# Cross-attention in 64-token chunks: turned squares by ScalarE copy and transfer, one store a block

**Profiler page.** How to read it: one execution, slowest core, us unless ns; L and a number is a source line. 1 busy time by engine, 2 the same in 40 slices (tenths; PEclk the granted TensorE clock), 3 DMA queues, 4 the chain that set the end, 5 groups by cost and what they waited for, 6 DMA issues and landing times.

```text
span 2205.5 us, 96354 instructions
## 1 busy us (share of the span) xinstructions
PE 2031.7 (92%) x42504; PEld 1652.8 (75%) x42504; DVE 1697.9 (77%) x2053; ACT 1277.6 (58%) x1921; POOL 1553.7 (70%) x1062
## 2 busy tenths in 40 slices
PE   7999999999999999999999999999999999999994
PEld 6787777777777777777777777777777777778773
DVE  5787877777778777777777778777777777878774
ACT  4565555665566655566555656555665556656553
POOL 4776776767667767677776777766776767767663
PEclk9999999999999999999999999999999999999996
DMA  5666666666666666676676666666666676676665
GB/s 160 156 175 190 195 191 200 177 180 188 198 186 190 189 187 182 193 197 187 181 193 185 196 188 185 186 192 186 190 188 187 182 200 195 188 195 180 194 170 156
DMA packets 294111, 410.05 MB, mean 186 GB/s; under 512 B 47424, under 2 KB 113216, under 8 KB 293696
## 3 DMA queue, kind: packets, MB, share of 16 engines
q1 hardware_dynamic: 293696, 403.89, 65.4%
HBM read 168.82 MB, written 67.11 MB: 107 GB/s over the span
## 4 chain that ended last, share of the span: by engine, by line
PE 40%; SPq 33%; DMA 7%; POOL 7%; issue 6%; DVE 5%; ACT 1%; POOLq 0%; ACTq 0%; DVEq 0%
SPq L246 26%; PE proj_bank L291 16%; PE proj_bank L345 8%; PE proj_bank L323 7%; PE o_bank L392 5%; PE score_bank L368 4%; DMA prob_t<-squares 4%; DMA mask_all<-mask 3%; POOL prob L527 3%; SPq L220 2%; SPq L231 2%; DVE squares L625 2%; POOL neg_rows L557 1%; PE score_bank L361 1%; POOL y L544 1%
## 5 line engine op out<-in xcount | busy, mean ns | idle before, releaser
L527 POOL TENSOR_TENSOR prob<-prob,recip 128x1024 f32<-128x1024 f32 x256 | 487.2, 1903 | 355.4 <-DVE recip L617 348.1
L602 DVE TENSOR_REDUCE row_max<-score_bank 128x16 f32<-128x1024 f32 x256 | 313.3, 1224 | 316.7 <-PE score_bank L368 307.3
L435 ACT ACTIVATE prob<-prob 128x1024 f32<-128x1024 f32 x256 | 271.2, 1059 | 323.0 <-DVE prob L606 323.0
L625 DVE STREAM_TRANSPOSE squares<-prob 128x1024 f32<-128x1024 f32 x256 | 316.9, 1238 | 108.3 <-DMA prob_t<-squares 105.9
L557 POOL TENSOR_SCALAR neg_rows<-mask_all 128x512 bf16<-128x512 f32 x128 | 246.1, 1923 | 198.2 <-DMA mask_all<-mask 198.1
L291 PE MATMUL proj_bank<-ctx_hi,w_hi 128*128 128x512 f32 x1024 | 351.3, 424 | 9.0 <-POOL ctx_lo L534 4.3
L534 POOL TENSOR_TENSOR ctx_lo<-ctx_raw,ctx_hi 128x512 fp32r<-128x512 f32 x256 | 330.0, 1289 | 38.6 <-ACT ctx_hi L427 38.0
L544 POOL TENSOR_TENSOR y<-y,x_raw 128x512 f32<-128x512 f32 x256 | 323.8, 1286 | 7.5 <-DVE y L645 7.5
L291 PE MATMUL proj_bank<-ctx_hi,w_lo 128*128 128x512 f32 x1024 | 323.1, 397 | 0.4 <-issue 0.4
L392 PEld LDWEIGHTS o_bank<-prob_t,v_f 64*32 64x32 f32 x8192 | 183.1, 106 | 184.3 <-issue 183.7
L291 PE MATMUL proj_bank<-ctx_lo,w_hi 128*128 128x512 f32 x1024 | 320.2, 394 | 0.1
(11 more groups left out here) (43 smaller groups left out, 3666.7 us busy)
## 6 DMA issues: line engine op xcount, KB each, us to landing
prob_t<-squares SPq DMA_DIRECT2D x2048, 64.0 KB
ctx_raw<-ctx SPq DMA_DIRECT2D x128, 512.0 KB, 6.2
x_raw<-x SPq DMA_DIRECT2D x128, 512.0 KB
out<-y SPq DMA_DIRECT2D x256, 256.0 KB, 4.7
mask_all<-mask SPq DMA_DIRECT2D x128, 256.0 KB, 4.1
v_x<-v_f SPq DMA_DIRECT2D x256, 128.0 KB
y<-w_in_t SPq DMA_DIRECT2D x1, 768.0 KB, 4.5
y<-w_out_t SPq DMA_DIRECT2D x1, 256.0 KB, 4.6
```

Source lines behind the costliest of these rows:

```text
L527: pool.tensor_tensor(part, part, slots(recip[:, u % 2, :]), ALU.mult).then_inc(norm_done, 1)
L602: dve.tensor_reduce(row_max[:, :].rearrange("p (r c) -> p r c", c=CPU), rows, AX_X, ALU.max).then_inc(max_done, 1)
L625: dve.transpose(squares[:, u % 2, :, :, :], prob[:, u % 2, :, :, :].rearrange("p r c (b j) -> p b (r c) j", j=SQ)).then_inc(turned, 1)
```

**Timings so far.**

| What | Value |
|---|---|
| time, median of three executions | 2195.8 us |
| profiled execution: its own time / its span | 2207.34 us / 2205.5 us |
| TensorE (PE) busy | 2031.7 us, 92% |
| VectorE (DVE) busy | 1697.9 us, 77% |
| GpSimd (POOL) busy | 1553.7 us, 70% |
| ScalarE (ACT) busy | 1277.6 us, 58% |
| DMA queue q1, share of 16 engines | 65.4%, 403.89 MB |
| chain that ended last, by engine | PE 40%; SP queue 33%; DMA 7%; POOL 7%; issue 6%; DVE 5% |
| PE busy in 0 to 100 us / 2100 to 2206 us | 84.95 us / 74.06 us |
| mean granted TensorE clock | 0.98 |

**Reference program.**

```python
def _chunk_attn(q, k, v, masks, W_in, b_in, W_out, b_out):      # q = k = v = ctx_4096
    N, C, T = q.shape
    H, Dh = (NUM_HEADS, C // NUM_HEADS)
    nc = T // CHUNK
    Wq, Wk, Wv = jnp.split(W_in, 3, axis=0)
    bq, bk, bv = jnp.split(b_in, 3, axis=0)

    def proj(t, W, b):
        t = t.transpose(0, 2, 1) @ W.T + b
        return t.reshape(N, nc, CHUNK, H, Dh)
    ...
    scores = jnp.einsum('bnqhd,bnkhd->bnhqk', qh, kh) * scale
    km = masks[:, 0, :].reshape(N, nc, CHUNK)
    scores = scores + jnp.where(km[:, :, None, None, :] > 0, 0.0, NEG)
    attn = jax.nn.softmax(scores, axis=-1)
    out = jnp.einsum('bnhqk,bnkhd->bnqhd', attn, vh).reshape(N, T, C)
    out = out @ W_out.T + b_out
    return out.transpose(0, 2, 1) * masks

out = _chunk_attn(ctx, ctx, ctx, mask, ...) + x
mu = jnp.mean(out, axis=2, keepdims=True)
var = jnp.mean(jnp.square(out - mu), axis=2, keepdims=True)
return (out - mu) * jax.lax.rsqrt(var + EPS)
```

**Change tried.** In each unit ScalarE now copies the whole of `squares` into `prob_t` on the same partitions, once VectorE has turned them; the transfers then write the four pieces whose squares change partitions, over what the copy put there. The diagonal pieces are no longer transferred, so a unit has four transfers in place of eight. The SyncE queue waits for the copy where it waited for the turn. Separately, the two stores of a block (one per half of the channels) become one store, issued when both halves are normalised.

```diff
             def store(n):
 ...
-                for f in range(HALVES):
-                    sp.wait_ge(z_done, 2 * n + f + 1)
-                    sp.dma_start(out[bass.ds(batch, 1), f * P:(f + 1) * P, j * BLOCK:(j + 1) * BLOCK].rearrange(
-                        "b p t -> (b p) t"), y[:, batch % 2, f, j, :]).then_inc(out_stored[batch % 2][j][f], 16)
+                sp.wait_ge(z_done, 2 * n + 2)
+                sp.dma_start(out[bass.ds(batch, 1), :, j * BLOCK:(j + 1) * BLOCK].rearrange(
+                    "b (f p) t -> p (b f) t", p=P), y[:, batch % 2, :, j, :]).then_inc(out_stored[batch % 2][j], 16)
 ...
             def move_probs(B, u):
 ...
-                sp.wait_ge(turned, count(B, UNITS, u + 1))
-                wait(sp, pv_done, count(B, UNITS, u - 1))
+                sp.wait_ge(squares_copied, count(B, UNITS, u + 1))
                 for f in range(HALVES):
                     for a in range(2):
-                        for b in range(2):
-                            source = slice(f * CHUNK + a * SQ, f * CHUNK + (a + 1) * SQ)
-                            target = slice(f * CHUNK + b * SQ, f * CHUNK + (b + 1) * SQ)
-                            sp.dma_start(prob_t[target, u % 2, a, :, :],
-                                         squares[source, u % 2, b, :, :]).then_inc(moved[u], 16)
+                        b = 1 - a
+                        source = slice(f * CHUNK + a * SQ, f * CHUNK + (a + 1) * SQ)
+                        target = slice(f * CHUNK + b * SQ, f * CHUNK + (b + 1) * SQ)
+                        sp.dma_start(prob_t[target, u % 2, a, :, :],
+                                     squares[source, u % 2, b, :, :]).then_inc(moved[u], 16)
 ...
+            def copy_squares(B, u):                       # ScalarE
+                if not unit_there(B, u):
+                    return
+                act.wait_ge(turned, count(B, UNITS, u + 1))
+                wait(act, pv_done, count(B, UNITS, u - 1))
+                act.activation(prob_t[:, u % 2, :, :, :].rearrange("p a n q -> p (a n q)"),
+                               squares[:, u % 2, :, :, :].rearrange("p b n q -> p (b n q)"),
+                               ACT.Copy).then_inc(squares_copied, 1)
 ...
                     normalise(done, 1)
+                    copy_squares(B, u)
                     for f in range(HALVES):
                         if h == 0:
                             values(B, j + 1, f)
```

More of the change, by code:

```diff
@@ L106, in attention_kernel @@
         x_loaded = [sem(f"x_loaded{j}") for j in range(2)]
-        out_stored = [[[sem(f"out_stored{i}{j}{f}") for f in range(HALVES)] for j in range(BLOCKS)] for i in range(2)]
+        out_stored = [[sem(f"out_stored{i}{j}") for j in range(BLOCKS)] for i in range(2)]
         pool_const = sem("pool_const")
@@ L132, in attention_kernel @@
         turned = sem("turned")
+        squares_copied = sem("squares_copied")
         moved = [sem(f"moved{u}") for u in range(UNITS)]
@@ L274, in _ @@
                 for j in range(BLOCKS):
-                    for f in range(HALVES):
-                        sp.wait_ge(out_stored[i][j][f], 16 * BATCHES // 2)
+                    sp.wait_ge(out_stored[i][j], 16 * BATCHES // 2)
         @block.tensor
@@ L384, in probs_times_v @@
                     pe.wait_ge(o_f_done, n + 1)
-                pe.wait_ge(moved[u % UNITS], 128 * (n // BLOCKS + 1))
+                pe.wait_ge(moved[u % UNITS], 64 * (n // BLOCKS + 1))
                 for c in range(CPU):
@@ L623, in turn @@
                 if unit_there(B, u - 2):
-                    dve.wait_ge(moved[(u - 2) % UNITS], 128 * (B + (u - 2) // UNITS + 1))
+                    dve.wait_ge(moved[(u - 2) % UNITS], 64 * (B + (u - 2) // UNITS + 1))
                 dve.transpose(squares[:, u % 2, :, :, :], prob[:, u % 2, :, :, :].rearrange(
@@ L643, in output @@
                 batch, j = B + m // BLOCKS, m % BLOCKS
-                wait(dve, out_stored[batch % 2][j][f], 16 * (batch // 2))
+                wait(dve, out_stored[batch % 2][j], 16 * (batch // 2))
                 dve.scalar_tensor_tensor(out=y[:, batch % 2, f, j, :], in0=proj_bank[:, f, :],
```

**Estimate beforehand.** The prediction took SyncE's queue as the bound, passing to TensorE: 128 x 15.51 = 1985 us plus 15 + 32 us idle gives 2032 us; between that and 2106 us it expected 2070 us, 8 times in 10 within 2035 to 2125 us.

**After the run.** New time over old: 0.934, so faster.

The changed kernel takes 2053.3 us, the median of four executions (2049.26 to 2056.41), against 2197.97 us for the kernel before in the same comparison. The ratio is 0.934, with a 95% interval from 0.9319 to 0.9362. The profiled execution took 2053.5 us, with a span of 2051.7 us. That of the kernel before took 2207.34 us, some 9 us more than the median, so the two spans differ by 153.8 us and the medians by 144.7 us.

The account below looks back on a forecast made before the run.

Parts of the forecast that it names:

- the queue of SyncE: Steady state: it issues without a pause, filling almost all of the 17 us a pair of units takes; TensorE close behind.
- What leaves the queue: SyncE queue: four moves, about 2.8 us a unit, and perhaps half the store's issue go, some 6 us a pair.
- How late the squares come: From turn to place: latency falls, since four issues and a copy are shorter than eight issues; no size given.
- What the copy costs: ScalarE: one 128x1024 copy a unit at 1059 ns, 271 us in all; may hold evictions by 0.7 us or so.
- the forecast sum of 1549 us: ScalarE's busy time: 1277.6 us before plus 271 us of copies, staying below TensorE.
- The rival: ScalarE's copy waits for VectorE's turn, holds evictions TensorE needs, all 271 us land on TensorE: 2303 us; slower 0.04.
- The forecast's floor: TensorE as bound over the whole kernel: 128 x 15.51 = 1985 us plus head and tail idle, 15 + 32 us: 2032 us.
- The step that missed: Between 2032 and 2106 us, 2070 us expected, some waits on VectorE, GpSimd and the mask staying.
- The forecast's other bound, 2106 us: TensorE: only its direct wait of 90 us for the moved squares is taken off, giving 2106 us.

**Why the prediction was right.**

**What bounded the kernel before.** The prediction took the queue of SyncE, which issues all transfers one after the other, for the limit and TensorE for the next one. That held, and it is the main cause: cutting the moves per unit from eight to four took the queue out of the chain (33% to 0%), and four tiny transfers of 4 KB put back in each unit, with 1/16 of the bytes that had gone, raised the time from 2053 to 2143 us. Carrying all the old bytes in four moves a unit left it at 2060 us. These two are single executions, far apart beside the 7 us between the four executions of the changed kernel. So it was in the main the number of issues, at a median of 0.59 us each whether 4 or 64 KB, and not the bytes. What stays open is some 31 us: with the two stores merged and eight full moves a unit, as many transfers as with the four tiny ones added, the kernel took 2174 and not 2143 us.

The Trainium skill's page "Perfetto Trace Analysis", section What "DMA-bound" means, lists an issuing sequencer solid with DMA slices as a limit of its own and says that the slices are descriptor generation, not data movement. The trace before agrees that the queue was solid: 80 us of waits in 2205.5 us. The same section of the Trainium skill goes on that large descriptors are what matters there. The runs here differ: a move with 128 bytes a partition held the queue 592 ns in the median, one with 2048 bytes 591 ns, so fewer transfers were what mattered. The Trainium skill's page "DMA: Bandwidth & Descriptors", section "Issuing engines are not separate DMA queues", calls the time to initiate a transfer usually small beside the transfer. For one move of the squares after the change it is about a quarter (0.59 us of issue, 2.5 us from issue to landing), yet with 2948 issues in one queue before, their sum of 2008 us was the limit.

**What leaves the queue.** The prediction took off some 2.8 us a unit for the moves and half a store; a unit's moves took 5.34 to 5.84 us and now take 2.97 us. Over the whole trace the issues of the queue fell from 2008 to 1202 us, which is 6.3 us a pair of units (one block), where about 6 us were forecast. The prediction counted the merged store into the relief, and rightly gave it no time of its own: with two stores a block and only the squares changed the kernel took 2056.56 us, against 2053.3 us. With the merged store alone it took 2173.61 us.

**How late the squares come.** The prediction let the way from VectorE's turn to the squares' place shorten because four issues and a copy take less time than eight issues, which by its own figures saves some 1.7 us. It shortened far more: in the traces the median from the end of a turn to the end of the unit's last issue fell from 12.1 to 4.5 us. Before, the first move of a unit was issued 6.3 us after the turn, because the queue was behind; after, it is issued 1.8 us after it, with the copy in between.

**What the copy costs.** 271 us of ScalarE were forecast and 270.5 us measured. ScalarE's busy time came to 1487 us rather than the forecast sum of 1549 us, since activations that stand back to back overlap in the trace by about 0.1 us (one starts at 1006.46 us while the one before it, begun at 1005.75 us, runs 0.81 us). The rival, in which the copy holds evictions that TensorE needs and costs up to 2303 us, did not come about. Some evictions do start later now: one in ten of the values' starts over 1.0 us after its last matmul, where nine in ten started within 0.1 us before. They no longer find ScalarE idle and waiting for them, as its waits for the projections of values and queries show, the first two lines from before and the others from after (us in total, times, longest):

```profile
ACT q_f L457 <- PE proj_bank L291: 159.6, 213, 2.3
ACT v_f L474 <- PE proj_bank L323: 137.2, 195, 0.9
...
ACT q_f L466 <- PE proj_bank L291: 38.4, 69, 1.0
...
ACT v_f L483 <- PE proj_bank L323: 22.8, 71, 1.0
```

But TensorE waited for one of these evictions only once, for 0.8 us.

**The sum.** The forecast's floor was 128 pairs of units at 15.51 us of TensorE, 1985 us, and 47 us in which TensorE idles in head and tail: 2032 us. A pair measures 15.48 us in the chain after the change, and TensorE idles 42 us in head and tail (15.7 + 26.7). Its busy time is 1999.4 us, 14 us more than the pairs were reckoned at, and its whole idle time 52.3 us: 2051.7 us.

**The step that missed** is the last one, that some waits on VectorE, GpSimd and the mask would stay; it put 38 us on the floor to come to 2070 us. The measured span lies 20 us above the floor: TensorE is busy 14 us more than reckoned, idles 5 us less in head and tail, and only about 10 us of idle are left between them, 0.7 us of it from 600 to 1100 us. So the waits that were to stay cost 10 us and not 38 us. The wait for the mask was no limit of its own but the late queue at second hand. GpSimd's rows show it (L557, L567 and L569 are one statement): first the kernel before, then the changed one, then the changed one with the four tiny transfers a unit put back:

```profile
L557 POOL TENSOR_SCALAR neg_rows<-mask_all 128x512 bf16<-128x512 f32 x128 | 246.1, 1923 | 198.2 <-DMA mask_all<-mask 198.1
...
L567 POOL TENSOR_SCALAR neg_rows<-mask_all 128x512 bf16<-128x512 f32 x128 | 246.5, 1925 | 0.0
...
L569 POOL TENSOR_SCALAR neg_rows<-mask_all 128x512 bf16<-128x512 f32 x128 | 246.3, 1924 | 194.9 <-DMA mask_all<-mask 194.3
```

The mask's own transfer takes 4.1 to 4.3 us from issue to landing in all three; it is late where the queue is full, because it stands behind the moves.

The forecast's other bound, 2106 us, missed for the same reason: it took off only the 90.3 us that TensorE waited for the moves directly. TensorE's idle fell by 121.5 us, and 32.3 us of busy time went besides. Much of that busy time goes with the granted clock, here in three stretches of the kernel before (start:end us, length, then busy us and count of PE, PEld, which is TensorE's weight loading, DVE, ACT and POOL, granted clock, DMA share, GB/s):

```profile
1048.00:1050.80 2.80, 0.92 (x67) 0.80 (x70) 0.58 (x2) 1.21 (x2) 2.68 (x2) 1.00 0.56 146
1050.80:1054.20 3.40, 3.40 (x28) 2.70 (x24) 2.50 (x3) 0.40 (x1) 0.47 (x2) 0.50 0.75 175
1054.20:1057.60 3.40, 3.40 (x81) 2.79 (x80) 2.67 (x4) 1.75 (x3) 1.90 (x1) 1.00 0.90 298
```

TensorE had just stood idle for 1.9 us, and then ran 3.4 us at 0.50, the lower of the clock's two levels (1.2 GHz in place of 2.4). The kernel before has 19 such stretches, with 69 us of busy TensorE in them, and the 15 of them before its tail each follow an idle time of 1.2 to 2.9 us; the changed kernel has 6, with 21 us. The 128x512 matmuls of the projections start 427 ns apart at the lower level and 229 ns at the upper one (medians of the kernel before), so the 48 us that no longer run at the lower level had cost some 22 us, by estimate. What the other 10 us were is open.

The time lay inside the range of 2035 to 2125 us. That it came within 17 us of 2070 us is in part luck: 14 us of busy time that were not reckoned stood in for waits that did not stay.

**What to carry to other kernels.**

Sum the issue times of the queue that issues the transfers, as for any engine: a queue whose own waits are a few per cent of the span can be the limit, as it was here, where the DMA engines were at 65% and TensorE at 92%. Transfers put back with hardly any bytes tell issuing from carrying. The remedy here was fewer transfers, with an engine that had time to spare doing part of the work, and the two reliefs (fewer moves, one store) did not add once the next engine was reached. To forecast, price a stretch in which the next engine already runs unhindered and multiply it over the kernel; a single engine's wait row showed too little here, because the late queue also hid behind waits named for other engines and transfers.

**What was not expected of the hardware.**

The median issue on the queue takes 0.59 us, but in the kernel before 362 of 2948 took more than 0.9 us, up to 2.5 us; counted above 0.6 us each, these come to 278 us. They are there too when the queue waits 791 of 2052 us (190 of 1796 after the change) and on the 4 KB moves (up to 2.7 us). What lengthens them no run here shows.
